# Where a fused attention and feed-forward kernel sums its weights' magnitudes, and when it prepares its sixteen extra keys

## The chip, the cores and the metric

The kernel runs on one core of a Trainium2 chip. The metric is the device time of one execution in microseconds; the time of a kernel is the median over its runs. The core's engines are TensorE (PE in the profile: matrix products and transposes; PEld is its weight load), VectorE (DVE), ScalarE (ACT), GpSimd (POOL) and SyncE (SP, which here only issues DMAs). Each engine works through its own instructions in order and waits on semaphores that others raise.

## The reference, cut to what matters

32 batches of 100 queries attend to 345 keys of their own and, in a second softmax, to 16 extra keys; then a feed-forward layer with ternary weights follows.

```python
x_ln = layernorm(x)                                   # 32 x 100 x 512
q = ln(x_ln @ Wq + bq); k = ln(y_main @ Wk + bk); v = y_main @ Wv + bv   # 16 heads of 32
k_dca = ln(y_dca @ Wkv_dca[:, :512] + b); v_dca = y_dca @ Wkv_dca[:, 512:] + b   # the last 16 rows of y
ctx = softmax(q k^T * s) v + softmax(q k_dca^T * s) v_dca
x = x + ctx @ Wo + bo
# feed-forward, each weight w of w1, w2 (512 x 1408) and w3 (1408 x 512):
step = mean(|w|);  w_ternary = clip(round(w / step), -1, 1) * step
x = x + bitlinear(silu(bitlinear(ln(x), w1)) * bitlinear(ln(x), w2), w3)
```

So every weight of the feed-forward layer has to be read once for `mean(|w|)` and a second time to be rounded, and both have to be done before the feed-forward layer starts.

## The kernel before, in words

**Stages.** A setup of some 80 us loads and splits weights (each float is kept as a high and a low part, so that a product is three matmuls) and prepares the 16 extra keys and values of all 32 batches (`..._dca`). Then the attention runs through the 32 batches as a software pipeline: while batch b makes its scores, batch b-1 finishes its context, and the keys, queries and values of b+1 and b+2 are made. The order on each engine is written out by hand in its `body(b)` (b from -3 to 34; -2 and -1 are the setup), with waits between engines. The feed-forward layer follows in 25 tiles of 128 rows.

**The magnitudes.** The three weights lie in DRAM as 12 pieces of 128 x 1408 floats. `sum_piece` on ACT (L1083) takes one piece in one activation (Abs with an accumulator, one column of `wabs`) and issues the load of the piece after next on ACT's own DMA queue. `SUMS` puts six pieces beside batch 1 and six beside batch 2. Each batch has four places on ACT, `weight_pieces(b, g)`: g = 0 stands behind the batch's first four softmaxes (of sixteen), g = 1 behind the eighth, g = 2 behind the twelfth, g = 3 behind the last; `SUMMED` gives the places two, one, two and one piece. After batch 3's turn (`WEIGHED`) PE adds the columns over the partitions and DVE makes the scales (`sum_scale`).

**The ternary chunks.** 48 chunks of 128 x 352 are rounded on ACT (`round_piece`, L1093), clipped on DVE (`clip_pieces`, L1637) and cast to fp8 on ACT (`ternary_piece`, L1099), two a batch beside batches 5 to 28: rounding at g = 1 and 3, the cast one place later.

**What follows ACT's four places.** Behind g = 0 comes `affine_k(b, 1)` (L1168), whose bank PE needs for `turn_d` (L829); behind g = 2 comes `copy_pt` (L1200), which frees the bank for PE's next transposes of probabilities (`turn_p`, L806).

**The extra keys in the setup.** DVE: `refine_dca` and `norm_dca` (L1470) in body(-2); PE: `project_dca_v` (L691) and `turn_dca` (L697) at the end of body(-2), ahead of the queries' projection `project_q` (L669 with Wq) in body(-1); ACT: `copy_dca_v`, `affine_dca` in body(0); POOL: `low_dca`. The setup also has `spread_bias_v`, `fold_bias` (a product of the values' bias with Wo, PE L705, and its sum on DVE L1479), and `low_w` of Wo (DVE L1447), for which POOL waits (`o_ready`) before it goes on to body(0).

## Time and profile before

| | us |
|---|---|
| median of 3 runs (1221.94 to 1223.54) | 1223.16 |
| the profiled execution | 1221.55 |
| its span | 1219.68 |
| first scores of batch 0 (PE) | 81.25 |
| first scores of batches 1, 2, 3 | 106.30, 144.14, 184.01 |
| first scores of batch 31 | 948.14 |

The profiled execution is 1.6 us under the median of the runs. A batch is measured from the first matmul of its scores to that of the next one's. Queries come in tiles of 125 rows, so batches repeat in fives: batch b is to be compared with b + 5, b + 10 and so on. The trace is read by the busy time of each engine in a batch, and by the idle time of PE with what ended it.

### The profile page before, as it was taken

The numbers are of one execution on the slowest core, as the hardware profiler recorded it, in microseconds if no ns is written. First come the engines' busy times: TensorE is split into PE (matmuls) and PEld (weight loads), VectorE is DVE, ScalarE is ACT, GpSimd is POOL, SyncE is SP. The second block draws the span as 40 slices with busy tenths as digits, with TensorE's granted clock in tenths as the row PEclk, the third lists the DMA queues.
The fourth block names the chain that finished last, engine by engine and source line by source line (L and its number), as shares of the span: only waits on it lengthen the run. The fifth ranks groups of instructions, "written<-read, shape, count | busy, mean of one in ns | idle before, by whom it ended". The sixth has DMA issues, their size and how long they took to land.

```text
span 1219.7 us, 28942 instructions
## 1 busy us (share of the span) xinstructions
PE 1150.0 (94%) x10276; PEld 827.7 (68%) x10276; DVE 985.8 (81%) x2065; ACT 944.6 (77%) x2418; POOL 742.2 (61%) x518
## 2 busy tenths in 40 slices
PE   6588879999999999999999999999999799999997
PEld 2256657777777777777777777777776555555554
DVE  6967657888888898888888898888886568888885
ACT  2538787788888887888888887888887668888885
POOL 2486657777777787777777787777775122222221
PEclk9889889999999999999999999999999799999999
DMA  7033331221111212221111112221100101121110
GB/s 230 35 106 119 101 107 42 51 55 37 38 46 46 50 46 54 56 50 37 37 46 46 48 48 54 58 48 38 37 19 17 66 23 52 54 69 52 66 46 35
DMA packets 81437, 69.12 MB, mean 57 GB/s; under 512 B 48280, under 2 KB 62616, under 8 KB 81304
## 3 DMA queue, kind: packets, MB, share of 16 engines
q1 hardware_dynamic: 78520, 57.67, 17.3%
q10 hardware_dynamic: 2784, 9.71, 2.6%
q8 instruction: 80, 1.31, 0.5%
...
## 4 chain that ended last, share of the span: by engine, by line
PE 83%; ACT 8%; DVE 3%; issue 2%; POOL 2%; DMA 1%; ACTq 0%; SPq 0%; DVEq 0%; POOLq 0%
PE PJ L669 31%; PE PT L806 12%; PE Z L1002 10%; PE Z L796 6%; PE CTX L821 6%; PE PJ L1026 5%; ACT Pb L1186 3%; PE CTX L839 3%; PE PJ L753 2%; PE PT L1015 2%; ACT PTs L1200 1%; POOL kr L529 1%; ACT RW L1084 1%; PE PJ L718 1%; PE CTX L1015 1%
## 5 line engine op out<-in xcount | busy, mean ns | idle before, releaser
L529 POOL TENSOR_TENSOR kr<-kvar,half 128x16 f32<-128x16 f32 (+1 forms) x96 | 318.6, 3319 | 74.1 <-DVE kvar L1537 66.7
L1186 ACT ACTIVATE Pb<-Z,nmax 100x345 f32<-100x345 f32 x512 | 279.3, 563 | 25.9 <-DVE SD L1565 22.8
L1570 DVE TENSOR_REDUCE nmax<-Z 100x2 f32<-100x690 f32 x256 | 221.5, 868 | 41.2 <-PE Z L796 41.2
L1200 ACT ACTIVATE PTs<-PT 128x400 f32<-128x400 f32 (+1 forms) x384 | 195.0, 508 | 65.7 <-PE PT L806 63.6
L806 PE MATMUL PT<-ident,Pb 100*128 100x100 f32 (+1 forms) x1536 | 208.2, 259 | 18.4 <-ACT PTs L1200 16.4
L806 PEld LDWEIGHTS PT<-ident,Pb 100*128 100x128 f32 (+1 forms) x1536 | 165.7, 149 | 74.0 <-issue 38.5
L1002 PE MATMUL Z<-W,XQT 128*128 128x512 fp8e4 (+1 forms) x600 | 127.4, 362 | 0.2 <-DVE WS L1845 0.2
L1186 ACT ACTIVATION_READ_ACCUMULATOR Pb<-Z,nmax 100x1 f32 x512 | 113.0, 221 | 0.0
L529 POOL TENSOR_TENSOR qr<-qvar,half 125x16 f32<-125x16 f32 x26 | 76.7, 2948 | 41.4 <-DVE qvar L1519 41.3
L1002 PEld LDWEIGHTS Z<-W,XQT 128*128 128x128 bf16 x600 | 58.5, 98 | 57.8 <-issue 1.7
L821 PE MATMUL CTX<-PTs,V 128*32 128x100 f32 (+1 forms) x3072 | 95.1, 257 | 0.0
L526 POOL TENSOR_TENSOR KT1low<-KF,KT1high 128x512 fp32r<-128x512 f32 (+1 forms) x48 | 58.4, 1216 | 57.8 <-DVE KT1high L1552 57.8
L526 POOL TENSOR_TENSOR KT0low<-KF,KT0high 128x512 fp32r<-128x512 f32 (+1 forms) x48 | 58.7, 1223 | 53.9 <-DVE KT0high L1552 53.9
L1530 DVE TENSOR_TENSOR Kb<-PJ,Bk 128x512 f32<-128x512 f32 (+1 forms) x96 | 65.7, 684 | 24.7 <-PE PJ L669 11.4
L627 POOL TENSOR_TENSOR fs<-fs,ones_half 128x2 f32<-128x2 f32 (+1 forms) x27 | 18.4, 681 | 106.2 <-DVE fs L1798 106.2
L821 PEld LDWEIGHTS CTX<-PTs,V 128*32 128x32 f32 (+1 forms) x3072 | 66.1, 112 | 24.1 <-issue 18.6
L529 POOL TENSOR_TENSOR fs<-fs,half 128x1 f32<-128x1 f32 (+1 forms) x52 | 32.2, 619 | 69.5 <-DVE fs L1821 69.5
L1168 ACT ACTIVATE KF<-PJ,norm 128x512 f32<-128x512 f32 (+1 forms) x96 | 72.2, 752 | 0.9 <-ACT RW L1084 0.9
L1155 ACT ACTIVATE Ksq<-Kb 128x512 f32<-128x512 f32 (+1 forms) x96 | 60.8, 634 | 11.6 <-DVE Kb L1530 11.6
L1026 PE MATMUL PJ<-W,HQT 128*128 128x512 fp8e4 x275 | 68.4, 383 | 0.0
L1845 DVE SCALAR_TENSOR_TENSOR WS<-Z,fs,SG 128x512 f32<-128x512 f32 (+1 forms) x75 | 52.6, 702 | 19.0 <-ACT SG L1375 18.2
L1542 DVE TENSOR_TENSOR Kb<-Kb,kr 128x512 f32<-128x512 f32 (+1 forms) x96 | 65.5, 682 | 1.0 <-POOL kr L529 1.0
...
## 6 DMA issues: line engine op xcount, KB each, us to landing
...
RW<-w1r ACTq DMA_DIRECT2D x4, 704.0 KB, 4.6
RW<-w2r ACTq DMA_DIRECT2D x4, 704.0 KB, 4.1
```

Of the source, the lines that this page charges most:

```text
L526: pool.tensor_tensor(dst, full, high.bitcast(F32), ALU.subtract).then_inc(ready, 1)
L529: pool.tensor_tensor(dst, src, half[0:rows, 0:n], ALU.pow).then_inc(ready, 1)
L669: mm = pe.matmul(out_, l, r, start=n == 0, stop=n == len(terms) - 1)
L796: mm = pe.matmul(S[j][0:S1, 0:SW], QT[i][r, g, S1 * (b[1] % 5):S1 * (b[1] % 5) + S1], KT[p][m][r, g, :], start=n == 0, stop=n == 2)
L806: mm = pe.transpose(PT[0:ROWS[c], j * S1:j * S1 + S1], Pb[0:S1, g % 2, j, c * P:c * P + ROWS[c]], ident[0:S1, 0:S1])
L821: mm = pe.matmul(CTX[HD * j:HD * j + HD, g * S1:g * S1 + S1], V[b[1] % 2][0:K, c, HD * h:HD * h + HD], PTs[CH * (g % 2) + c][0:K, j * S1:j ...
L1002: mm = pe.matmul(bank_[:, 0:NCOL[n]], XQT[t[1] % 2][:, c * P:c * P + P], W12[w][:, c * HID + NOFF[n]:c * HID + NOFF[n] + NCOL[n]], start=c ...
L1026: mm = pe.matmul(YB[:, :], HQT[:, k * P:k * P + P], W3[:, k * QD:k * QD + QD], start=k == 0, stop=k == HC - 1)
L1168: act.activation(KF[(b[1] + c) % 2][:, :, 0:R], src, ACT.Identity, bias=KB_, scale=KW).then_inc(kt_full, 1)
L1186: act.activation(Pb[0:S1, g % 2, j, :], S[j][0:S1, 0:MAIN], ACT.Exp, bias=nmax[:, h:h + 1], accum_out=rsum[b[1] % 2][:, h:h + 1]).then_inc ...
L1200: act.activation(PTs[CH * (g % 2) + c][0:ROWS[c], :], PT[0:ROWS[c], 0:GROUP * S1], ACT.Copy).then_inc(pt_copied, 1)
L1570: dve.tensor_reduce(nmax[:, h:h + 2], Z[0:S1, 2 * i:2 * i + 2, 0:MAIN], X, ALU.max, negate=True).then_inc(s_max, 1)
```

## The change

Four things change.

1. The sums go in 24 halves of 128 x 704. Six (`EARLY`) are loaded in the setup into the space of the ternary weights (`RAW`, of which W1 to W3 are now fp8 views) and summed on ACT in body(-1), between `copy_dca_v(0)` and `copy_dca_v(1)`. The other 18 go two a batch beside batches 0 to 8, at g = 0 and g = 2. SP issues the loads, not ACT. `WEIGHED` is batch 9.
2. The 48 ternary chunks go two a batch beside batches 11 to 22 and three a batch beside 23 to 30 (rounding at g = 1, 2, 3).
3. The extra keys: `refine_dca` and `norm_dca` move on DVE to body(-1), behind `var_q`; `turn_dca` on PE to body(-1), behind `project_q` and the first `project_k`; `affine_dca(2)`, `first_dca`, `affine_dca(3)` on ACT behind `affine_k(0, 1)`; all four `low_dca` on POOL behind `q_norm`.
4. On PE `fold_bias` moves to the end of body(-1), on DVE its sum too; `low_w` of Wo goes ahead of `low_x`, `spread_bias_v` behind `high_k(0, 2)`.

```diff
-        SUMS = {1: range(0, 6), 2: range(6, 12)}
-        WEIGHED = (0, 3)
-        TERNARY = {5 + k: (None, 2 * k, None, 2 * k + 1) for k in range(CHUNKS // 2)}
+        SUMS = {k: (EARLY + 2 * k, None, EARLY + 2 * k + 1, None) for k in range((HALVES - EARLY) // 2)}
+        WEIGHED = (0, 9)
+        TERNARY = {11 + k: (None, 2 * k, None, 2 * k + 1) for k in range(12)}
+        TERNARY.update({23 + k: (None, 24 + 3 * k, 25 + 3 * k, 26 + 3 * k) for k in range(8)})
...
 (SP)
+            def load_half(h):
+                m, k = divmod(h, 2)
+                n, c = divmod(m, 4)
+                if h >= EARLY:
+                    sp.wait_ge(f_loaded[h % 2], loads(h) - 16)
+                    need(sp, f_abs, h - 3)
+                sp.dma_start(half_place(h), raw[n][:, c * HID + k * (HID // 2):c * HID + (k + 1) * (HID // 2)]).then_inc(f_loaded[h % 2], 16)
...
             load_y((0, 1))
+            for h in range(EARLY):
+                load_half(h)
...
                     store_x1(out_tile(prev2))
+                for h in pieces(SUMS, next1):
+                    if h is not None:
+                        load_half(h)
                 load_chunks(next1)
...
 (POOL)
                     k_norm(next1, 2)
-                    if at(b, -1):
-                        low_dca(0)
-                        low_dca(1)
...
                     q_norm(tile(next1))
                     if at(b, -1):
-                        low_dca(2)
-                        low_dca(3)
+                        for t in range(DT):
+                            low_dca(t)
...
 (PE: behind project_k(next2, 0))
+                    if at(b, -1):
+                        for t in range(DT):
+                            turn_dca(t)
...
                     turn_k(next1, 2, A)
-                    if at(b, -1):
-                        fold_bias()
...
                             project_dca_v(t)
-                        for t in range(DT):
-                            turn_dca(t)
...
                     project_v(next1, 2, A)
+                    if at(b, -1):
+                        fold_bias()
...
 (ACT)
+            def sum_half(h):
+                act.wait_ge(f_loaded[h % 2], loads(h))
+                act.activation(half_place(h), half_place(h), ACT.Abs, accum_out=wabs[:, h:h + 1]).then_inc(f_abs, 1)
...
             def weight_pieces(b, g):
-                if at(b, 0) and g == 1:
-                    act.wait_ge(d_stored, 48)
-                    load_piece(0)
-                    load_piece(1)
-                if pieces(SUMS, b):
-                    for q in SUMMED[g]:
-                        sum_piece(pieces(SUMS, b)[q])
+                if pieces(SUMS, b) and pieces(SUMS, b)[g] is not None:
+                    sum_half(pieces(SUMS, b)[g])
...
                         square_dca(2)
+                        copy_dca_v(0)
+                        for h in range(EARLY):
+                            sum_half(h)
+                        copy_dca_v(1)
                         high_w(Wq, wqf, wq_centred, 2, wq_high)
                         square_dca(3)
-                        copy_dca_v(0)
+                        copy_dca_v(2)
                         rsqrt_dca()
...
 (DVE)
                     bias_q(tile(next1), B)
-                    if at(b, -1):
-                        spread_bias_v()
...
                     var_q(tile(next1))
+                    if at(b, -1):
+                        refine_dca()
+                        for t in range(DT):
+                            norm_dca(t)
...
+                    if at(b, -1):
+                        low_w(Wo, wof, wo_high, o_ready)
...
                     high_k(next1, 2)
+                    if at(b, -1):
+                        spread_bias_v()
...
                     bias_k(next2, 2, B)
                     if at(b, -2):
-                        refine_dca()
-                        norm_dca(0)
-                        norm_dca(1)
                         dve.wait_ge(bias_loaded, 16 * 4)
                         centre_bias(Bq, 3)
-                        norm_dca(2)
-                        norm_dca(3)
+                    if at(b, -1):
+                        fold_bias()
```

## Rows read from the trace of the kernel before

**Rows 1.** Windows by batch: 1, 2, 3, 6, 7, 8, 29; busy us per engine, PEclk
```profile
106.30:144.14 37.84, 30.74 (x275) 23.34 (x276) 23.73 (x48) 28.71 (x70) 22.03 (x12) 0.86 0.38 110
144.14:184.01 39.87, 31.81 (x283) 23.96 (x282) 22.49 (x47) 31.74 (x75) 24.11 (x12) 0.91 0.35 103
184.01:209.01 25.00, 24.97 (x271) 19.47 (x270) 21.16 (x44) 20.69 (x57) 16.61 (x12) 1.00 0.17 41
...
266.08:292.44 26.36, 25.75 (x275) 19.88 (x275) 22.41 (x47) 21.70 (x60) 20.69 (x12) 1.00 0.19 45
292.44:320.62 28.18, 28.10 (x282) 21.75 (x282) 25.37 (x49) 23.81 (x66) 23.57 (x12) 1.00 0.15 38
320.62:346.12 25.50, 25.45 (x271) 19.55 (x270) 22.21 (x46) 21.79 (x61) 17.95 (x12) 1.00 0.22 54
...
894.51:922.61 28.10, 28.10 (x287) 21.93 (x287) 23.08 (x48) 21.67 (x60) 22.04 (x13) 1.00 0.12 22
```

**Rows 2.** Timeline of PE, batches 1 and 2: start, us, instruction [idle before, ended by]
```profile
118.81 0.41 PE L829 MATMUL PJ<-ident,DE 100*128 100x100 f32 x2 [3.19 <-ACT KF L1168]
...
138.86 0.53 PE L806 MATMUL PT<-ident,Pb 100*128 100x100 f32 x4 [3.47 <-ACT PTs L1200]
...
158.18 0.39 PE L829 MATMUL PJ<-ident,DE 100*128 100x100 f32 x2 [3.18 <-ACT KF L1168]
...
175.97 0.53 PE L806 MATMUL PT<-ident,Pb 100*128 100x100 f32 x4 [3.10 <-ACT PTs L1200]
```

**Rows 3.** Timeline of ACT in batch 1, places g = 0 and g = 2
```profile
114.14 1.40 ACT L1084 ACTIVATE RW<-RW 128x1408 f32<-128x1408 f32 x1
...
117.97 0.78 ACT L1168 ACTIVATE KF<-PJ,norm 128x512 f32<-128x512 f32 x1 [0.47 <-ACT RW L1084]
...
134.42 1.41 ACT L1084 ACTIVATE RW<-RW 128x1408 f32<-128x1408 f32 x1
...
138.21 0.50 ACT L1200 ACTIVATE PTs<-PT 89x400 f32<-89x400 f32 x1 [0.41 <-ACT RW L1084]
```

**Rows 4.** Tile RW: each instruction on the weights, ns min/median/max
```profile
L1093 ACT ACTIVATE RW<-RW,wscale x48: 586/589/649, 251.6 to 891.9; 128x352 f32<-128x352 f32 x48
...
L1099 ACT ACTIVATE W<-RW x48: 514/534/552, 258.6 to 902.3; 128x352 fp8e4<-128x352 f32 x48
...
L1084 ACT ACTIVATE RW<-RW x12: 1365/1377/1413, 114.1 to 180.5; 128x1408 f32<-128x1408 f32 x12
L1084 ACT ACTIVATION_READ_ACCUMULATOR RW<-RW x12: 185/192/237, 115.4 to 181.8; 128x1 f32 x12
```

**Rows 5.** Timelines of the setup, DVE and then PE
```profile
39.80 2.29 DVE L1447 TENSOR_TENSOR Wqlow<-wqf,Wqhigh 128x2048 fp32r<-128x2048 f32 x1 [0.25 <-ACT Wqhigh L1104]
...
45.80 1.29 DVE L1470 TENSOR_TENSOR DK<-Z,dr 128x512 f32<-128x512 f32 x2
...
56.78 3.66 DVE L1519 TENSOR_SCALAR qvar<-qvar 125x16 f32<-125x16 f32 x1
...
65.99 0.68 DVE L1502 TENSOR_TENSOR XNTlow<-PJ,XNThigh 128x500 fp32r<-128x500 f32 x1 [1.81 <-ACT XNThigh L1144]
...
73.81 2.29 DVE L1447 TENSOR_TENSOR Wolow<-wof,Wohigh 128x2048 fp32r<-128x2048 f32 x1
...
50.41 0.47 PE L669 MATMUL PJ<-Wqhigh,XNThigh 128*125 128x512 f32 x1
...
70.63 3.63 PE L705 MATMUL CTX<-wof,Bkd 128*128 128x512 f32 x8
...
81.25 0.41 PE L796 MATMUL Z<-KT0high,QThigh 32*100 32x362 f32 x4 [1.45 <-issue]
...
87.34 0.47 PE L669 MATMUL PJ<-Wkhigh,Y0high 128*128 128x512 f32 x1 [1.92 <-POOL Y0low L526]
```

**Rows 6.** Transfers: one piece's load to landing; the setup's window 27.5 to 30 (last: GB/s)
```profile
RW<-w1r ACTq DMA_DIRECT2D x4, 704.0 KB, 4.6
...
27.50:30.00 2.50, 1.69 (x4) 0.39 (x3) 2.09 (x5) 1.20 (x2) 2.50 (x1) 1.00 0.00 0
```

More of the change, by code:

```diff
@@ L58 @@
 CHUNKS = 3 * QC * HID // CHUNK
+HALVES = 24
+EARLY = 6
 NCOL = [512, 512, HID - 1024]
@@ L94, in build @@
         QW, QB_, KW, KB_, DW, DB = (norm[:, i:i + 1] for i in range(6))
-        W12 = [sb(f"W{n}", [P, QC * HID], F8) for n in (1, 2)]
-        W3 = sb("W3", [P, HC * QD], F8)
-        wabs = sb("wabs", [P, 12])
+        RAW = [sb(f"W{n}", [P, HID]) for n in (1, 2, 3)]
+        W1, W2, W3 = (r[:, :].bitcast(F8) for r in RAW)
+        W12 = [W1, W2]
+        wabs = sb("wabs", [P, HALVES])
         wsum = sb("wsum", [P, 3])
@@ L378, in rounded_in_front, with half_place, loads @@
             return [at_[g - 1]] if at_ and at_[g - 1] is not None else []
+        def half_place(h):
+            k = h // 2 % 2 * (HID // 2)
+            if h < EARLY:
+                return RAW[h // 2][:, h % 2 * (HID // 2):(h % 2 + 1) * (HID // 2)]
+            return RW[h % 2][:, k:k + HID // 2]
+        def loads(h):
+            return 16 * (EARLY // 2 if h < EARLY else h // 2 + 1)
         def chunk_place(q):
@@ L426, in load_dca @@
                                      :, :, u, :]).then_inc(vd_loaded[p], 16)
-            def load_chunks(b):
-                for q in pieces(TERNARY, b)[1::2]:
-                    n, c = divmod(q, CHUNKS // 3)
-                    sp.wait_ge(f_abs, 12)
-                    sp.wait_ge(f_loaded[q % 2], 16 * (6 + q // 2))
-                    need(sp, f_quant, q - 3)
-                    sp.dma_start(chunk_place(q), raw[n][:, c * CHUNK:c * CHUNK + CHUNK]).then_inc(f_loaded[q % 2], 16)
+            def load_half(h):
[5 more added lines that the diff above has]
+                sp.dma_start(half_place(h), raw[n][:, c * HID + k * (HID // 2):c * HID + (k + 1) * (HID // 2)]).then_inc(f_loaded[h % 2], 16)
+            def load_chunks(b):
+                for q in pieces(TERNARY, b):
+                    if q is not None:
+                        n, c = divmod(q, CHUNKS // 3)
+                        sp.wait_ge(f_abs, HALVES)
+                        sp.wait_ge(f_loaded[q % 2], 16 * (HALVES // 2 + q // 2))
+                        need(sp, f_quant, q - 3)
+                        sp.dma_start(chunk_place(q), raw[n][:, c * CHUNK:c * CHUNK + CHUNK]).then_inc(f_loaded[q % 2], 16)
             def store_x1(t):
@@ L458, in _ @@
             load_dca((0, 0))
+            for h in pieces(SUMS, (0, 0)):
+                if h is not None:
+                    load_half(h)
             sp.wait_ge(o_ready, 1)
@@ L470, in body @@
                     store_x1(out_tile(prev2))
+                for h in pieces(SUMS, next1):
+                    if h is not None:
+                        load_half(h)
                 load_chunks(next1)
@@ L767, in turn_r @@
                 if isinstance(b[0], int) and b == WEIGHED:
-                    pe.wait_ge(f_abs, 12)
-                    pe.matmul(bk_[:, 500:512], ones[:, :], wabs[:, :], start=True, stop=True).then_inc(f_sum, 1)
+                    pe.wait_ge(f_abs, HALVES)
+                    pe.matmul(bk_[:, 480:480 + HALVES], ones[:, :], wabs[:, :], start=True, stop=True).then_inc(f_sum, 1)
             def project_o(b, t, bk_):
@@ L1075, in _ @@
                 act.dma_start(bvT[:, i, :], src).then_inc(bias_loaded, 16)
-            def load_piece(m):
-                n, c = divmod(m, 4)
-                act.dma_start(RW[m % 2][:, :], raw[n][:, c * HID:c * HID + HID]).then_inc(f_loaded[m % 2], 16)
-            def sum_piece(m):
-                act.wait_ge(f_loaded[m % 2], 16 * (m // 2 + 1))
-                act.activation(RW[m % 2][:, :], RW[m % 2][:, :], ACT.Abs, accum_out=wabs[:, m:m + 1]).then_inc(f_abs, 1)
-                act.wait_ge(f_abs, m + 1)
-                if m + 2 < 12:
-                    load_piece(m + 2)
+            def sum_half(h):
+                act.wait_ge(f_loaded[h % 2], loads(h))
+                act.activation(half_place(h), half_place(h), ACT.Abs, accum_out=wabs[:, h:h + 1]).then_inc(f_abs, 1)
             def round_piece(q):
-                m = 12 + q
-                act.wait_ge(f_loaded[m % 2], 16 * (m // 2 + 1))
+                act.wait_ge(f_loaded[q % 2], 16 * (HALVES // 2 + q // 2 + 1))
                 act.wait_ge(f_step, 1)
@@ L1246, in body @@
                     if at(b, 0):
-                        for t in (1, 2, 3):
-                            copy_dca_v(t)
+                        copy_dca_v(3)
                 if live(prev2):
@@ L1255, in body @@
                     square_k(b, 2)
-                    if at(b, 0):
-                        affine_dca(0)
-                        affine_dca(1)
                 if live(prev2):
@@ L1275, in body @@
                     if at(b, 0):
-                        affine_dca(2)
-                        first_dca()
-                        affine_dca(3)
+                        affine_dca(0)
+                        affine_dca(1)
                 if live(prev2):
@@ L1290, in body @@
                     affine_k(b, 1, B)
+                    if at(b, 0):
+                        affine_dca(2)
+                        first_dca()
+                        affine_dca(3)
                 if live(prev2):
@@ L1603, in sum_scale @@
                 dve.wait_ge(f_sum, 1)
-                then(dve.tensor_reduce(wsum[:, :], bk_[:, 500:512].rearrange("p (n c) -> p n c", c=4), X, ALU.add))
+                then(dve.tensor_reduce(wsum[:, :], bk_[:, 480:480 + HALVES].rearrange("p (n c) -> p n c", n=3), X, ALU.add))
                 then(dve.tensor_scalar(wdeq[:, :], wsum[:, :], 1.0 / (QD * HID), QUANT_EPS, ALU.mult, ALU.max))
@@ L1736, in body @@
                         var_dca(3)
-                    if at(b, -1):
-                        low_w(Wo, wof, wo_high, o_ready)
                 if live(prev):
@@ L1746, in body @@
                     high_q(next1, tile(next1))
-                    if at(b, -1):
-                        fold_bias()
                 if query(next2):
```

1 line of the change is left out of this document (removed).

## The prediction

> **What bounds the kernel now.** I read the windows by batch first, then PE's timeline with its idle times, then ACT's. From batch 3 on PE is the bound: 24.97 of 25.00 us busy in batch 3, 28.10 of 28.10 in batch 29, clock at its full level [rows 1]. Batches 1 and 2 are the exception. Batch 1 takes 37.84 us where batch 6, its like five later, takes 26.36; batch 2 takes 39.87 where batch 7 takes 28.18 [rows 1]. That is 11.48 + 11.69 = 23.2 us more. PE's timeline says why: each has two long waits for ACT, 3.19 and 3.47 us in batch 1, 3.18 and 3.10 in batch 2 [rows 2]. They stand exactly behind places g = 0 and g = 2 of ACT, where two pieces of 1408 columns lie: 114.14 to 117.97 and 134.42 to 138.21, some 3.8 us each [rows 3]. PE's granted clock falls in these batches too, to a mean of 0.86 and 0.91 of full [rows 1]; between the two levels, 2.4 and 1.2 GHz, that loses 0.14 x 37.84 + 0.09 x 39.87 = 8.9 us. So the 23.2 us are four long waits of 12.9 us, the clock that fell behind them, and shorter waits.
>
> The setup is bound by chains across engines. The queries' projection starts at 50.41 although its weight was ready at 39.80 + 2.29 = 42.1 [rows 5]: PE has `turn_dca` ahead of it, which waits for `norm_dca` on DVE.
>
> **Slack at ACT's places.** At g = 0 the pair put 3.83 us in and PE waited 3.19, so 0.64 us were free; at g = 2 it was 3.79 and 3.47, so 0.32 free [rows 2, 3]. What a batch with two ternary chunks pays is seen whole: batch 8 (two) takes 25.50, its like, batch 3 (none), 25.00; so 0.5 us, for two roundings of 0.59 and two casts of 0.53 spread over four places [rows 1, 4].
>
> **Part 1: the sums leave batches 1 and 2.** They become batches of the kind of 6 and 7 in all but the halves: **-23.2 us**. The clock belongs to this, since from batch 3 on, where PE no longer waits, it stays full [rows 1].
>
> **Part 2: two halves beside each of batches 0 to 8.** No instruction of 704 columns stands in the trace. A line through 352 columns (0.589) and 1408 (1.377) gives 0.85 us, and with the accumulator read of 0.19, less what neighbours overlap, I take 0.9 us as an estimate [rows 4]. The bounds are one rounding (0.6) and half of the pair's span (1.9). At g = 0 it exceeds 0.64 free by 0.25; at g = 2 it exceeds 0.32 by 0.6: 0.85 us a batch. Against the two chunks' 0.5 that is +0.35; over batches 1 to 8, 8 x 0.35 = **+2.8**. From below: hidden like most of the two chunks' work, or better, -0.5 a batch; from above the whole 1.8, +1.3 a batch. Batches 3 and 4 had no chunks before (+0.5 each by this count), 9 and 10 have none now (-0.5 each), so these cancel; the five short steps of `sum_scale` go from batch 4's turn to batch 10's. Batch 0 pays **+0.3**: at g = 0 no transpose of a batch before it waits, only g = 2 counts.
>
> The loads cost nothing: SP issues them where the chunks' loads stood, a whole place ahead, and a load of twice the size lands in 4.6 us [rows 6]. SP's waits in `load_half` are for halves summed a batch earlier, so nothing queues behind them. ACT loses two short issue gaps a place (0.47 and 0.41 in rows 3), which is in the 23.2.
>
> **Part 3: three chunks beside batches 23 to 30.** g = 2 now has a cast and a rounding, g = 3 too, and DVE has a third clip ahead of g = 3's softmaxes. At g = 2 some 0.5 us more come on a place whose 0.32 us are used up: +0.5. At g = 3 some 0.4 come on a place whose slack I don't know: 0 to 0.7, with the clip. I take +0.6 a batch: 8 x 0.6 = **+4.8**; from 0 (all hidden) to 1.2 (all paid). Batches 29 and 30 had no chunks: **+1.0** for their first two. The third chunk's load waits on SP until ACT's cast at g = 3. Behind it on SP stand the next batch's loads of x and y, which begin only in the next batch anyway, as the first thing that waits there is the sum `add_x`. So that wait costs nothing; if that cover is gone, x is late for `turn_x`, a third of a batch further on.
>
> **Part 4: the setup.** DVE drops `refine_dca` and four `norm_dca` (2 x 1.29, [rows 5], and some 1.5 with the wait ahead of them) from before the queries' and keys' steps: about 4.1 us earlier. PE starts `project_q` at 42.1 rather than 50.41, 8.3 earlier. The extra keys come later in turn. I went through the engines' orders by hand with the old durations (estimates, all of them): DVE is through `moments_x(0)` at 46.2 and, past the keys' steps, the split of Wv and `high_y(1)`, through `bias_q` at 50.4; `var_q` behind ACT's square ends at 52; `refine_dca` takes 1.0, so `norm_dca(0)` starts at 53 (45.80 before); four norms and four transposes in turn take DVE and PE to 56.4. ACT's eight `affine_dca` activations of 0.67 us, with `affine_k(0, 1)` and `first_dca` between them, run from 54.4 to 61, then come `high_x(1)` and, on DVE, `low_x(1)`, over at 62.5 instead of 66.67 [rows 5]. From there on PE has the same work, with `fold_bias` (3.63) now last, and DVE's 2.29 us for Wo, for which POOL waited until 76.10, now lies in its wait for `high_x` (1.81 idle) [rows 5]. First scores: about 76.0, 5.2 us earlier. But a **new wait** comes: DVE stands at its sum of `fold_bias` until PE ends it at 76.0, and behind it are queued `moments_x(1)`, `high_k(1, 0)`, `var_k(1, 2)`, `high_y(2)` and the first row maxima. The maxima so gain 2.9 us only, and `project_k(2, 0)`, which waited 1.92 us for POOL at 87.34 [rows 5], starts at about 82.9, 4.4 earlier. I take **-3.5**, nearer to the maxima. Bounds: 0 (below) and -7 (5.2 plus the 1.92 of idle).
>
> The six early halves: 2.1 MB on SP's queue behind the setup's loads, which end before 27.5; the transfers then stand at 0 GB/s [rows 6]. Three pieces' worth one by one would take 3 x 4.6 = 13.8 us; beside each other I expect them by 30, when ACT comes to them. 6 x 0.9 = 5.4 us of ACT then lie in its wait for DVE to centre Wq, which lasts to about 37.9 (ACT's copy of Wq ends just ahead of 39.80 [rows 5], and takes 1.9). That wait is what hides them; if the loads come at 36, the copy is some 4 us late, and all of part 4 is lost with it.
>
> The trace shows what a short step on DVE can meet: the second step of `var_q`, on 16 columns, took 3.66 us while POOL ran its subtractions [rows 5], nearly all of it a wait. The Trainium skill, SBUF — State Buffer, "Who interferes with whom", says that DVE and GpSimd share one pair of ports under an exclusive lock, and that the second to come is blocked for the whole instruction. The trace agrees with that row. It speaks against this change, which puts four POOL subtractions in one run behind the queries.
>
> **The sum.** -23.2 + 2.8 + 0.3 + 4.8 + 1.0 - 3.5 = -17.8 us. The profiled execution took 1221.55, so 1203.75 for it; it lies 1.6 us under the median, so **1205.4 us** for the median.
>
> **Rivals.**
> - *All hidden.* ACT's free time moves about, so that halves cost nothing (-0.5 against two chunks) and third chunks nothing: -23.2 - 4.0 + 1.0 - 3.5 = -29.7, **1193.5 us**. For it: 1.1 us of casts and 1.2 of roundings cost 0.5 together. Against it: 0.32 us free at g = 2.
> - *The setup gives nothing.* A short DVE step stuck behind POOL's four subtractions loses the same 3.5 us that it lost once before [rows 5]; or the early loads come late. **1208.9 us**. For it: the one such wait in the setup before. Against it: DVE has waits of its own there, which cover part of it. (The Trainium skill's rule on the shared ports, named above, would bring the same.)
> - *The clock stays low in batches 1 and 2*, since the setup ahead of them still has PE waiting. 8.9 us don't come back: **1214.3 us**. Against it: the clock was full in batch 3 directly behind batch 2.
> - *Slower: ACT is paid in full.* In batches 1 and 2 ACT's pieces (some 11.5 us each) cost PE 11.5 and 11.7: past its slack each us costs one. If halves (1.8) and three chunks (2.7) do so in their 17 batches, where PE waits at `turn_d` and `turn_p`: 8 x 1.3 + 1.8 + 8 x 2.2 + 1.0 = 30.8, less 23.2 and 3.5: +4.1, **1227.3 us**. It decides from (26.7 - 1.3) / 16 = 1.6 us a batch over that of a batch with two chunks. Against it: two chunks, some 2.2 us of ACT, cost 0.5.
>
> **How the numbers follow.** Forecast 0.52 (1202 to 1208.5), all hidden 0.13 (1190 to 1198), no gain in the setup 0.18 (1207 to 1212), clock 0.10 (1211 to 1217), paid in full 0.04; 0.03 for the unknown. The range 1195 to 1214 takes in the first, third, half of the clock's and part of the hidden's. About 0.2% (2.4 us) is what a measurement of this kernel can tell from no change. Faster 0.94, same 0.03, slower 0.03.
>
> **What would show it.** Batches 1 and 2 at about 27 and 28.5 us with the clock full; batches 3 to 8 within 1 us of before; batches 23 to 30 longer by 0.6, the longest waits behind g = 2; first scores at about 76 with DVE idle ahead of its sum of `fold_bias`; ACT's six early sums over by 37.9. I am wrong if batches 0 to 8 or 23 to 30 lose over 1.6 us each, or if the first scores are not earlier.

## The result, and the profile after

The changed kernel takes **1214.48 us** (median of 4, 1213.56 to 1216.64) against 1223.15: ratio 0.9933, 95% interval 0.9916 to 0.9951. That is 8.7 us faster, half of the forecast 17.8, and just above the range's end of 1214. The profiled execution took 1213.56 us, the fastest of the four; its span is 1211.7, 8.0 less than before; the working below goes by that profile.

First the windows by batch of the changed kernel, from one batch's first scores matmul to the next one's (from, to, length; busy us and instructions of PE, PEld, DVE, ACT, POOL; PE's granted clock, DMA share, GB/s): batches 0, 1, 2, 3, 6, 7, 8, 29, 30, to be laid beside [rows 1].

```profile
81.07:109.54 28.47, 23.43 (x173) 17.27 (x173) 21.74 (x44) 19.55 (x55) 21.10 (x11) 0.88 0.22 64
109.54:136.85 27.31, 26.09 (x275) 19.91 (x275) 23.68 (x48) 23.11 (x64) 22.08 (x12) 1.00 0.18 46
136.85:165.70 28.85, 28.18 (x282) 21.69 (x282) 24.01 (x47) 23.49 (x65) 23.51 (x12) 1.00 0.17 43
165.70:191.60 25.90, 25.48 (x271) 19.59 (x270) 21.86 (x44) 21.90 (x61) 17.57 (x12) 1.00 0.26 65
...
250.16:277.31 27.15, 25.95 (x275) 19.87 (x275) 21.41 (x45) 22.06 (x61) 20.62 (x12) 1.00 0.23 55
277.31:306.21 28.90, 28.21 (x282) 21.67 (x283) 23.85 (x47) 23.49 (x65) 23.51 (x12) 1.00 0.19 51
306.21:332.06 25.85, 25.45 (x271) 19.59 (x271) 21.87 (x44) 21.90 (x61) 17.53 (x12) 1.00 0.17 40
...
883.25:912.06 28.81, 28.25 (x289) 21.99 (x288) 24.21 (x50) 23.66 (x65) 22.21 (x13) 1.00 0.15 37
912.06:940.11 28.05, 25.53 (x263) 18.43 (x262) 16.11 (x34) 21.04 (x60) 11.41 (x8) 0.94 0.16 43
```

Batches 1 and 2 lost 10.5 and 11.0 us and their clock is full; batches 3 to 8 and 23 to 30 have PE waiting a little. PE's timeline says where (start, us, instruction, idle ahead and what ended it): batch 1, batch 2, and batch 24 with its third chunk.

```profile
119.01 0.39 PE L859 MATMUL PJ<-ident,DE 100*128 100x100 f32 x2 [0.15 <-ACT KF L1190]
132.57 0.53 PE L836 MATMUL PT<-ident,Pb 100*128 100x100 f32 x4 [0.47 <-ACT PTs L1222]
...
159.25 0.54 PE L836 MATMUL PT<-ident,Pb 100*128 100x100 f32 x4 [0.45 <-ACT PTs L1222]
...
766.14 0.53 PE L836 MATMUL PT<-ident,Pb 100*128 100x100 f32 x4 [0.55 <-ACT PTs L1222]
```

The waits stand where those of [rows 2] stood, behind g = 0 and g = 2, cut from over 3 us to under 0.6. A half costs ACT what the forecast took, some 0.82 us and its accumulator (view by tile, ns min/median/max):

```profile
L1110 ACT ACTIVATE RW<-RW x18: 791/824/847, 88.8 to 324.2; 128x704 f32<-128x704 f32 x18
L1110 ACT ACTIVATION_READ_ACCUMULATOR RW<-RW x18: 198/232/256, 89.5 to 324.9; 128x1 f32 x18
```

**The setup did not shorten.** PE's timeline, beside [rows 5]: the queries' projection, `project_k(1,0)`, the values, the fold of Wo (`fold_bias`), the first scores, `project_k(2,0)`.

```profile
45.73 0.79 PE L699 MATMUL PJ<-Wqhigh,XNThigh 128*125 128x512 f32 x1 [5.47 <-ACT KF L1190]
...
54.35 0.76 PE L699 MATMUL PJ<-Wkhigh,Y1high 128*128 128x512 f32 x1 [3.03 <-POOL Y1low L559]
...
67.34 0.74 PE L699 MATMUL PJ<-Wvhigh,Y0high 128*128 128x512 f32 x1 [4.33 <-DVE XNTlow L1520]
...
77.55 3.59 PE L735 MATMUL CTX<-wof,Bkd 128*128 128x512 f32 x8
81.07 0.41 PE L826 MATMUL Z<-KT0high,QThigh 32*100 32x362 f32 x4
...
88.94 0.77 PE L699 MATMUL PJ<-Wkhigh,Y0high 128*128 128x512 f32 x1 [3.71 <-POOL Y0low L559]
```

The first scores begin at 81.07 (before 81.25), batch 1 at 109.54 (before 106.30). DVE in the same stretch: the split of Wq, the queries' variance, the new place of the keys' norm, the split of Wo, x's low part, the sum of the fold, the first row maxima.

```profile
40.05 2.29 DVE L1465 TENSOR_TENSOR Wqlow<-wqf,Wqhigh 128x2048 fp32r<-128x2048 f32 x1 [0.66 <-ACT Wqhigh L1126]
...
53.09 1.15 DVE L1537 TENSOR_SCALAR qvar<-qvar 125x16 f32<-125x16 f32 x1
...
54.40 1.10 DVE L1482 TENSOR_TENSOR cmean<-cmean,dvar 128x64 f32<-128x64 f32 x1
...
56.02 1.29 DVE L1488 TENSOR_TENSOR DK<-Z,dr 128x512 f32<-128x512 f32 x2
...
60.16 2.76 DVE L1465 TENSOR_TENSOR Wolow<-wof,Wohigh 128x2048 fp32r<-128x2048 f32 x1
66.60 0.68 DVE L1520 TENSOR_TENSOR XNTlow<-PJ,XNThigh 128x500 fp32r<-128x500 f32 x1 [3.69 <-ACT XNThigh L1166]
...
81.18 0.69 DVE L1497 TENSOR_TENSOR Bo<-CTX,Bo 128x512 f32<-128x512 f32 x1 [4.07 <-PE CTX L735]
...
84.25 0.86 DVE L1588 TENSOR_REDUCE nmax<-Z 100x2 f32<-100x690 f32 x1
```

The split of Wq starts 0.25 us later than in [rows 5], so ACT's wait hid the six early halves, although the first of them was there for ACT only at 32.91 and not by 30 (first line of ACT below). DVE stands 4.07 us for PE's fold; the maxima follow the first scores by 3.2 us. In the kernel before (DVE's timeline) they followed them by 0.9:

```profile
82.14 0.86 DVE L1570 TENSOR_REDUCE nmax<-Z 100x2 f32<-100x690 f32 x1
```

ACT: the first early half, the two table loads of `rsqrt_dca`, `affine_k(0,0)` behind them, the first of the extra keys' activations, and the last pair's.

```profile
32.91 0.79 ACT L1110 ACTIVATE W<-W 128x704 f32<-128x704 f32 x1 [2.93 <-DMA W<-w1r]
...
41.00 1.28 ACT L1135 ACT_TABLE_LOAD   x1
...
43.46 1.28 ACT L1137 ACT_TABLE_LOAD   x1
...
44.92 0.76 ACT L1190 ACTIVATE KF<-PJ,norm 128x512 f32<-128x512 f32 x1
...
57.84 0.78 ACT L1152 ACTIVATE Yd<-Z,norm 128x512 f32<-128x512 f32 x1 [5.50 <-PE Z L727]
...
64.13 0.78 ACT L1152 ACTIVATE Yd<-Z,norm 128x512 f32<-128x512 f32 x1 [1.21 <-POOL KDTlow L559]
```

POOL: the keys' scale ahead of the split of y that `project_k(1,0)` waits for; three of the four subtractions on the extra keys; behind batch 0's first scores the next keys' scale and the split of y that `project_k(2,0)` waits for.

```profile
47.67 4.86 POOL L562 TENSOR_TENSOR kr<-kvar,half 89x16 f32<-89x16 f32 x1 [0.53 <-DVE kvar L1555]
52.51 1.70 POOL L559 TENSOR_TENSOR Y1low<-Yf,Y1high 128x722 fp32r<-128x722 f32 x1
...
59.36 5.90 POOL L559 TENSOR_TENSOR KDTlow<-Yd,KDThigh 128x512 fp32r<-128x512 f32 x3 [1.09 <-ACT KDThigh L1153]
...
83.37 3.73 POOL L562 TENSOR_TENSOR kr<-kvar,half 89x16 f32<-89x16 f32 x1 [0.47 <-DVE kvar L1555]
87.07 1.72 POOL L559 TENSOR_TENSOR Y0low<-Yf,Y0high 128x722 fp32r<-128x722 f32 x1
```

**Where the 8.0 us of the span come from**, stretch by stretch from the batches' starts:

| stretch | forecast | measured |
|---|---|---|
| setup and batch 0 | -3.5 + 0.3 = -3.2 | +3.2 |
| batches 1 and 2 | -23.2 + 0.7 = -22.5 | -21.6 |
| batches 3 to 8 | +1.0 + 2.1 = +3.1 | +4.3 |
| batches 9 and 10 | -1.0 | -0.2 |
| batches 23 to 28 | +3.6 | +3.1 |
| batches 29 and 30 | +2.2 | +3.2 |

The rest is equal. 6.4 of the 9.8 us between the forecast and this profile lie in the setup and batch 0. Of the 3.2 us lost there, the table below puts 2.3 in PE's idle time from 36 us on and 0.9 in its busy time.

### The profile page after: what moved, and what is told of

It reads as the page before. It is cut to its first block, busy times and chain, and to the rows that moved or that the text cites. A ratio compares the mean times of both kernels' runs of the same rounds, so it can differ in the third digit from the quotient of the medians.

```text
span 1211.7 us, 28993 instructions
## 1 busy us (share of the span) xinstructions
PE 1145.7 (95%) x10276; PEld 822.9 (68%) x10276; DVE 982.4 (81%) x2065; ACT 945.8 (78%) x2442; POOL 745.5 (62%) x518
## 4 chain that ended last, share of the span: by engine, by line
PE 75%; ACT 15%; issue 4%; DVE 3%; DMA 2%; POOL 2%; SPq 0%; ACTq 0%; POOLq 0%
PE PJ L699 29%; PE PT L836 10%; PE Z L1033 10%; ACT Pb L1208 6%; PE Z L826 5%; PE PJ L1057 5%; PE CTX L851 5%; ACT PTs L1222 3%; PE CTX L869 3%; PE PT L1046 2%; PE PJ L783 2%; ACT KF L1190 1%; DMA W<-w1r 1%; PE PJ L859 1%; PE PJ L748 1%
## 5 line engine op out<-in xcount | busy, mean ns | idle before, releaser
L836 PE MATMUL PT<-ident,Pb 100*128 100x100 f32 (+1 forms) x1536 | 205.3, 256 | 18.1 <-ACT PTs L1222 16.4
L1560 DVE TENSOR_TENSOR Kb<-Kb,kr 128x512 f32<-128x512 f32 (+1 forms) x96 | 65.4, 682 | 0.4 <-POOL kr L562 0.4
```

The source lines that it names most:

```text
L836: mm = pe.transpose(PT[0:ROWS[c], j * S1:j * S1 + S1], Pb[0:S1, g % 2, j, c * P:c * P + ROWS[c]], ident[0:S1, 0:S1])
```

## The experiments

All are edits of the changed kernel. The table has them all with that kernel and the one before: median; ratio to the kernel before on the same chip, with its interval; the profile's first scores and start of batch 1; and from the window of 36.00 to batch 1's start PE's busy time, the rest of it (idle; a few matmul records can be missing, which counts as idle, so 1 us there is near the limit) and the granted clock.

| kernel | us | ratio | scores | batch 1 | PE busy | PE idle | clock |
|---|---|---|---|---|---|---|---|
| before | 1223.15 | 1 | 81.25 | 106.30 | 50.47 | 19.83 | 0.85 |
| after | 1214.48 | 0.9933 [0.9916, 0.9951] | 81.07 | 109.54 | 51.40 | 22.14 | 0.86 |
| e2 old setup | 1209.51 | 0.9888 [0.9866, 0.9909] | 83.53 | 107.73 | 52.03 | 19.70 | 0.86 |
| e3 fold's sum late | 1210.26 | 0.9885 [0.9869, 0.9902] | 83.27 | 106.75 | 52.54 | 18.21 | 0.83 |
| e9 keys only | 1209.25 | 0.9878 [0.9855, 0.9901] | 80.66 | 106.34 | 51.30 | 19.04 | 0.85 |
| e5 x ahead of keys | 1212.55 | 0.9906 [0.9889, 0.9922] | 80.74 | 106.70 | 49.24 | 21.46 | 0.88 |
| e6 fold in the gap | 1210.70 | 0.9900 [0.9882, 0.9917] | 80.20 | 106.53 | 51.17 | 19.36 | 0.85 |
| e7 affine first | 1214.56 | 0.9929 [0.9903, 0.9954] | 83.29 | 111.77 | 54.48 | 21.29 | 0.80 |
| e4 places 1, 3 | 1208.79 | 0.9880 [0.9864, 0.9897] | 82.67 | 111.10 | 53.36 | 21.74 | 0.84 |
| e8 = e4+e5+e6 | 1202.91 | 0.9831 [0.9807, 0.9855] | 80.56 | 105.55 | 49.24 | 20.31 | 0.90 |
| e10 = e2+e4 | 1205.20 | 0.9843 [0.9823, 0.9863] | 81.48 | 107.89 | 50.60 | 21.29 | 0.88 |
| e12 = e9+e4 | 1201.51 | 0.9836 [0.9814, 0.9858] | 79.97 | 105.78 | 50.54 | 19.24 | 0.85 |
| e11 = e8+e7 | 1199.76 | 0.9815 [0.9791, 0.9839] | 78.38 | 103.39 | 46.71 | 20.68 | 0.92 |
| e13 = e11, y first | 1204.30 | 0.9845 [0.9830, 0.9859] | 81.35 | 107.87 | 52.09 | 19.78 | 0.86 |

The same matmuls take PE 46.7 to 54.5 us in that window, at granted clocks of 0.92 and 0.80. So first scores must not be compared by themselves: the idle is the better measure of an edit, and the clock is read beside it. Three pairs have the same instructions ahead of the first scores, which still differ by 1.6 us (the changed kernel and e4), 2.05 (e2 and e10) and 0.7 (e9 and e12).

The clock also makes a difference where no edit reaches. Batch 30, whose instructions are the same in the changed kernel and in all edits, takes 26.5 us in six profiles (e2, e6, e8, e9, e11, e12), 28.05 in three (the changed kernel, e4, e7) and 29.35 in four (e3, e5, e10, e13). Its windows in e8 and in e13 (the changed kernel's is above):

```profile
901.40:927.89 26.49, 23.96 (x261) 17.43 (x260) 16.11 (x34) 21.04 (x60) 11.44 (x8) 1.00 0.15 40
```

```profile
904.26:933.62 29.36, 26.83 (x263) 19.74 (x262) 16.09 (x34) 21.20 (x60) 11.42 (x8) 0.88 0.16 39
```

The columns from the profile belong to one execution of each kernel, which lies between 1.6 us below the median (e6) and 2.8 above it (e13). Differences of 1 to 2 us between two edits are therefore not told apart here.

### Which part of the setup lost

**e2, the setup's old order.** On all engines the extra keys and the fold stand again as before (shown for PE); halves, chunks and the six early halves stay.

```diff
-                    if at(b, -1):
-                        for t in range(DT):
-                            turn_dca(t)
...
                     turn_k(next1, 2, A)
+                    if at(b, -1):
+                        fold_bias()
...
                         for t in (1, 2, 3):
                             project_dca_v(t)
+                        for t in range(DT):
+                            turn_dca(t)
...
                     project_v(next1, 2, A)
-                    if at(b, -1):
-                        fold_bias()
```

> The changed kernel with its setup put back in the order of before on DVE, PE, ACT and POOL (parts 3 and 4 of the change undone); the six early halves, the eighteen halves beside the batches and the chunks stay as changed. In the changed kernel batch 1 starts at 109.54 us, 3.24 later than before (106.30), though the setup was to give 3.5 back. Theory (the new order of the setup loses): first scores at 81.2 to 81.8, batch 1 at 106.5 to 107.5, so 2 to 3 us less than the changed kernel, 1211.5 to 1212.5. Rival (the six early sums and their loads lose, not the order): batch 1 stays at 109 or later, and the time at 1214 to 1215.

Measured 1209.51, 5.0 us less than the change by the medians, and PE's idle is back at 19.70. So the setup's new order loses; the early halves, which stay, are not at fault. How much it loses is less sure: in the profile batch 1 starts 1.8 us earlier, and 1.6 of the 3.0 us that the span gains are batch 30's clock.

**e3, only DVE's sum of the fold later**, behind batch 0's first row maxima.

```diff
                     row_max(b, 0, 1)
+                if at(b, 0):
+                    fold_bias()
...
                         centre_bias(Bq, 3)
-                    if at(b, -1):
-                        fold_bias()
```

> One step moved: DVE's sum of fold_bias, at which it stands idle for 4.07 us up to 81.18, goes behind the first row maxima of batch 0. Theory (this wait holds back high_y(2), POOL's low_y(2) and with it project_k(2, 0)): DVE reaches high_y(2) at about 79 rather than 83.8, project_k(2, 0) starts at 85 to 86 rather than 88.94, PE's wait of 3.71 us ahead of it is under 1, batch 1 starts at 105.5 to 107, and the time is 3 to 4 us less than the changed kernel, about 1211. Rival (POOL's own chain or the clock holds project_k(2, 0)): it starts within 1 us of 88.9 and the time is the changed kernel's.

Measured 1210.26: one instruction put elsewhere gives 4.2 us by the medians, and in the profile batch 1 starts 2.8 us earlier. PE's idle falls by 3.9, and PE's timeline shows `project_k(2,0)`, which had waited 3.71:

```profile
87.91 0.50 PE L699 MATMUL PJ<-Wkhigh,Y0high 128*128 128x512 f32 x1 [0.41 <-DVE Qb L1529]
```

So DVE's wait is what reached PE. Behind the sum stood DVE's variance of the keys, which ended at 83.29; POOL's scale of the keys (83.37, 3.73 us) waited for it, `Y0low` stood behind that at 87.07, and PE behind `Y0low`. y's high part (`high_y`) was ready at 84.34, before POOL came to it.

**e9, only the fold's move undone**: `fold_bias` on PE and DVE, `low_w` of Wo and `spread_bias_v` in their old places; the extra keys stay behind the queries.

```diff
                     turn_k(next1, 2, A)
+                    if at(b, -1):
+                        fold_bias()
...
                     project_v(next1, 2, A)
-                    if at(b, -1):
-                        fold_bias()
```

> The changed kernel with only the fold of Wo undone: fold_bias, the split of Wo (low_w) and spread_bias_v stand on PE and DVE where they stood before; the second softmax's keys stay behind the queries, the early halves stay. It tells the new order of the keys from the new place of the fold. Theory 1 (the 6.4 us that the setup and batch 0 lost against the forecast come from DVE's wait for the fold's matmuls, with the maxima, the keys' steps and high_y queued behind it): as with the fold's sum put later, 1210 us, batch 1 starts at about 106 us. Rival (the keys behind the queries are what costs, since PE still can't start the queries' projection early and ACT's and POOL's long runs on the keys stand in front of x): 1214 us, batch 1 starts at 109.5 or later. Between 107 and 108.5 both take part.

Measured 1209.25, batch 1 at 106.34: the first theory, as far as batch 1. With e2 (1209.51) beside it the new order of the keys is worth nothing that these runs can tell, neither gain nor loss (e12 comes back to it). The fold's move is the loss.

### Why the first scores did not come earlier

**e7, ACT's `affine_k(0,0)` ahead of `rsqrt_dca`.**

```diff
                         copy_dca_v(2)
+                        affine_k(next1, 0, B)
                         rsqrt_dca()
...
-                    affine_k(b, 0, A)
+                    if not at(b, 0):
+                        affine_k(b, 0, A)
```

> The changed kernel with one step moved: ACT's affine_k(0,0), which empties the bank that the queries' projection needs, stands ahead of rsqrt_dca instead of behind it. Theory (PE's project_q(0) began at 45.73 instead of the forecast 42.1 because its bank was freed behind rsqrt_dca; but the first scores hang on the later chain through POOL's and ACT's keys): project_q begins at about 42.5, 3.2 us earlier, the first scores stay at 80 to 81 us or gain 1 us, total 1213.5 to 1214.5 us. Rival (the late start of project_q is itself what the forecast lost): first scores at 77.5 to 78, total 1211 us.

Measured 1214.56, no change. PE's timeline:

```profile
42.48 0.76 PE L699 MATMUL PJ<-Wqhigh,XNThigh 128*125 128x512 f32 x1 [1.20 <-DVE Wqlow L1467]
...
54.27 0.77 PE L699 MATMUL PJ<-Wkhigh,Y1high 128*128 128x512 f32 x1 [5.39 <-POOL Y1low L559]
```

The queries' projection starts at 42.48, where the forecast had it, and the next projection at 54.27, where it was: the 3.2 us turn into a wait for POOL's split of y. First scores at 83.29 fit neither expectation; PE's idle fell by 0.9 and its busy time rose by 3.1 at a clock of 0.80.

**e13, POOL's split of y ahead of the keys' scale** (`low_y(1)` ahead of `k_norm(0,2)`), in the kernel e11.

```diff
-                    k_norm(next1, 2)
+                    if not at(b, -1):
+                        k_norm(next1, 2)
                 if live(next2):
                     low_y(next2)
+                if live(next1):
+                    if at(b, -1):
+                        k_norm(next1, 2)
```

> The kernel with the four edits (1199.8 us), and on POOL the split of y (low_y(1)) ahead of the keys' scale k_norm(0,2), whose 4.86 us it followed. With the early queries' projection PE stood 5.39 us at project_k(1,0) for that split, in the one-edit run too, which is where the 3.2 us of the early projection went. Theory (that split is what PE waits for there, but DVE's norm of the second softmax's keys, behind the queries' variance, comes next, at 55.9): project_k(1,0) starts at some 51.5 instead of 54.3, its last matmul ends before the keys' transposes at 56.4, the first scores come 0 to 1 us earlier, total 1198.5 to 1200 us. Rival (POOL's chain sets the first scores by itself): 2.8 us come through, 1197 us. If project_k(1,0) stays at 54, the split did not hold it.

Measured 1204.30, above e11's 1199.76, which no expectation had. The ratios' intervals still touch, and of the 7.6 us between the two profiles 2.9 are batch 30 (29.36 against 26.48). PE, then DVE, then POOL:

```profile
51.78 0.76 PE L703 MATMUL PJ<-Wkhigh,Y1high 128*128 128x512 f32 x1 [2.75 <-POOL Y1low L559]
...
65.83 6.33 PE L739 MATMUL CTX<-wof,Bkd 128*128 128x512 f32 x8 [4.90 <-DVE Bkd L1499]
```

```profile
58.34 4.82 DVE L1471 TENSOR_TENSOR Wolow<-wof,Wohigh 128x2048 fp32r<-128x2048 f32 x1
```

```profile
51.59 2.90 POOL L562 TENSOR_TENSOR kr<-kvar,half 89x16 f32<-89x16 f32 x1
...
58.49 2.51 POOL L559 TENSOR_TENSOR KDTlow<-Yd,KDThigh 128x512 fp32r<-128x512 f32 x2
```

`project_k(1,0)` starts 2.5 us earlier, as the theory had it, and the whole chain runs 2 us ahead up to DVE's split of Wo. That met POOL's subtractions and took 4.82 us where e11's took 2.76; so the fold starts at 65.83, in e11 at 65.50. PE's idle fell by 0.9 in all; its busy time rose by 5.4. The fold alone took 6.33 us, in e11 (PE's timeline):

```profile
65.50 3.70 PE L735 MATMUL CTX<-wof,Bkd 128*128 128x512 f32 x8 [2.60 <-DVE Bkd L1495]
```

**e5, ACT's last two extra keys and the first chunk behind `high_x(1)`.**

```diff
                     affine_k(b, 1, B)
-                    if at(b, 0):
-                        affine_dca(2)
-                        first_dca()
-                        affine_dca(3)
...
                     high_x(tile(next1), A)
+                    if at(b, 0):
+                        affine_dca(2)
+                        first_dca()
+                        affine_dca(3)
```

> One block moved on ACT: affine_dca(2), first_dca and affine_dca(3) go behind square_k(1, 0) and high_x(1) instead of ahead of them. Theory (these steps, which wait for POOL's subtractions, hold up high_x(1), and so low_x(1) and project_v(0, 0), which PE waited 4.33 us for): high_x(1) at about 62, project_v(0, 0) at 63.5 to 64.5 rather than 67.34, first scores 2 to 3.5 us earlier than 81.07, the time 2 to 3 us less than the changed kernel, about 1212. Rival (the chain over POOL, low_dca, low_k(0, 1) and the keys' roots, sets the first scores): project_v(0, 0) earlier, but first scores within 1 us of 81.07 and no gain.

Measured 1212.55, 1.9 us less than the change, with overlapping intervals, so a gain is not shown. PE's timeline:

```profile
63.74 0.50 PE L699 MATMUL PJ<-Wvhigh,Y0high 128*128 128x512 f32 x1 [0.82 <-DVE XNTlow L1520]
...
66.95 0.53 PE L783 MATMUL PJ<-ident,Kb 89*128 89x89 f32 x4 [1.54 <-DVE Kb L1548]
...
72.40 0.63 PE L783 MATMUL PJ<-ident,Kb 128*128 128x128 f32 x4 [2.14 <-DVE Kb L1560]
```

The values' projection starts 3.6 us earlier and PE then waits twice for keys from DVE, the second of them (L1560) scaled with what POOL makes behind its subtractions. First scores 80.74: as the rival had them.

**e6, PE's fold in the idle time ahead of the values' projection**, `spread_bias_v` right behind DVE's split of Wo.

```diff
+                if at(b, -1):
+                    fold_bias()
                 if live(next1):
                     freed(...)
...
                     project_v(next1, 2, A)
-                    if at(b, -1):
-                        fold_bias()
```

> The changed kernel with PE's fold_bias moved into PE's idle of 4.33 us ahead of project_v(0,0), and spread_bias_v right behind DVE's split of Wo; DVE's sum of the fold stays at its place. Theory 1: the fold's 3.6 us of PE leave the path to the first scores, and DVE's wait of 4.07 us for it goes, since it is long done: first scores some 3 us earlier (78 us), no wait ahead of the sum, batch 1 starts at 106 us or earlier, total 1210 us or less. Rival (DVE now splits Wo and spreads the bias ahead of x's low part, and that chain, not PE, sets the first scores): first scores at 81 us as they are, DVE's wait is gone all the same, total 1212 us.

Measured 1210.70: DVE's wait is gone and the total is nearer the theory's, while first scores at 80.20 are nearer the rival's. PE waits 2.85 us for the spread bias ahead of the fold and then takes 5.40 for it, at a mean clock of 0.68:

```profile
65.60 5.40 PE L735 MATMUL CTX<-wof,Bkd 128*128 128x512 f32 x8 [2.85 <-DVE Bkd L1493]
```

### The halves' places

**e4, the halves at g = 1 and g = 3.**

```diff
-        SUMS = {k: (EARLY + 2 * k, None, EARLY + 2 * k + 1, None) for k in range((HALVES - EARLY) // 2)}
+        SUMS = {k: (None, EARLY + 2 * k, None, EARLY + 2 * k + 1) for k in range((HALVES - EARLY) // 2)}
```

> The eighteen halves at places g = 1 and g = 3 instead of 0 and 2; all else as changed. Theory (what counts is the slack at a place: 1.5 us at g = 1, 0.55 at g = 3, as batches 1 and 2 of the kernel before show it: a piece of 1.9 us at g = 1 made PE wait 0.37, one at g = 3 made it wait 1.34): a half of 0.87 us is free at g = 1 and costs 0.3 at g = 3; batches 1 to 8 are each 0.4 to 0.6 shorter than in the changed kernel, together 3 to 5 us, 1210 to 1211.5. Rival (PE pays for ACT's work wherever it stands, as ACT is late all along): batches 1 to 8 within 0.2 us each of the changed kernel, 1214 to 1215.

Measured 1208.79, 5.7 us less. Windows by batch: 1, 2, 3 and 8.

```profile
111.10:137.79 26.69, 25.97 (x275) 19.91 (x275) 23.22 (x48) 23.01 (x64) 22.09 (x12) 1.00 0.19 47
137.79:166.02 28.23, 28.02 (x283) 21.70 (x284) 23.64 (x47) 24.21 (x67) 23.21 (x12) 1.00 0.17 44
166.02:191.17 25.15, 25.12 (x272) 19.54 (x272) 21.75 (x44) 22.17 (x61) 17.57 (x12) 1.00 0.26 63
...
298.83:323.95 25.12, 25.09 (x272) 19.56 (x271) 21.43 (x45) 22.17 (x63) 17.60 (x11) 1.00 0.17 46
```

Each of batches 1 to 8 is 0.6 to 1.1 us shorter, 6.7 together. Batch 3 with two halves at g = 1 and g = 3 is 0.15 longer than without any [rows 1]: at these places a half is all but free, and at g = 0 and g = 2 two cost 0.83 us a batch more.

### Together

**e8**: the edits of e4, e5 and e6.

```diff
+        SUMS = {k: (None, EARLY + 2 * k, None, EARLY + 2 * k + 1) ...}
...
+                if at(b, -1):
+                    fold_bias()
                 if live(next1):
                     freed(...)
...
                     high_x(tile(next1), A)
+                    if at(b, 0):
+                        affine_dca(2)
+                        first_dca()
+                        affine_dca(3)
```

> Three edits of the changed kernel together: the halves at g = 1 and g = 3, fold_bias in PE's idle ahead of project_v(0,0), and ACT's last two keys and the first chunk behind high_x. Theory 1 (the costs are separate: halves at full places 5.5 to 6 us, DVE's wait 4 us, ACT's keys 1 to 2 us): 1214.5 - 5.7 - 4.2 - 1.5 = 1203 us. Rival (the two edits of the setup gain the same microseconds once): 1205 us. If it is over 1207, the halves' gain and the setup's are not separate either.

Measured 1202.91, on the first theory: the halves' gain and the setup's are separate.

**e10**: the edits of e2 and e4.

```diff
+        SUMS = {k: (None, EARLY + 2 * k, None, EARLY + 2 * k + 1) ...}
...
                         for t in (1, 2, 3):
                             project_dca_v(t)
+                        for t in range(DT):
+                            turn_dca(t)
```

> The halves at g = 1 and g = 3 of batches 0 to 8, and the setup in the order of the kernel before (keys and fold in their old places), with the six early halves kept. Theory 1 (undoing the setup's new order gives 5.0 us and the places 5.7, and they are separate): 1214.5 - 5.0 - 5.7 = 1204 us. Rival (in batch 0 the places g = 1 and g = 3 still hold the keys' work of the setup, so that part is lost): 1206 us.

Measured 1205.20, between the two, and not telling them apart.

**e12**: the edits of e9 and e4.

```diff
+        SUMS = {k: (None, EARLY + 2 * k, None, EARLY + 2 * k + 1) ...}
...
                     turn_k(next1, 2, A)
+                    if at(b, -1):
+                        fold_bias()
```

> The halves at g = 1 and g = 3, the fold of Wo in its old places on PE and DVE, the second softmax's keys behind the queries as in the change. Theory (the fold's place is the whole loss of the setup, 5 us, and the halves' places 5.7, separate): 1214.5 - 5.0 - 5.7 = 1204 us; the fold in PE's idle with the keys behind high_x (1202.9) is no more than 1.5 us better. Rival: the fold in PE's idle is worth more than its undoing, 1206 us here.

Measured 1201.51, no worse than e8: the fold in its old place is as good as in PE's idle. The rival falls. Against e10, which has the keys' old order, the median is 3.7 us lower, but the intervals overlap, and 2.9 of the 5.3 us between the profiles are batch 30. With the keys' new order batch 1 starts 2.1 us earlier here and 1.4 in e9 against e2, with 2.1 and 0.7 us less idle. So a small gain of that order is possible, and not shown.

**e11**: the edits of e8 and e7.

```diff
+        SUMS = {k: (None, EARLY + 2 * k, None, EARLY + 2 * k + 1) ...}
...
                         copy_dca_v(2)
+                        affine_k(next1, 0, B)
                         rsqrt_dca()
```

> Four edits of the changed kernel together: the halves at g = 1 and g = 3, fold_bias in PE's idle, ACT's last two keys behind high_x, and affine_k(0,0) ahead of rsqrt_dca. Against the run with the first three (1202.9 us) it tells what the early start of the queries' projection is worth where no wait for the fold stands behind it. Theory (a later chain sets the first scores): 1202 to 1203.5 us. Rival (the 3.2 us come through): 1199.7 us.

Measured 1199.76, where the rival had it. Yet its interval overlaps those of e8 and e12, and in the profile PE's idle is no less than e8's (20.68 against 20.31); what fell is PE's busy time, by 2.5 us, at a clock of 0.92 against 0.90. So that the early projection comes through is not shown. Both beat the kernel before and the changed one; two steps of the change put elsewhere (the halves, the fold) give most of it.

## Why the forecast was off

**Part 1 was right.** Batches 1 and 2 lost 21.6 us where, with their halves, 22.5 were expected, and their clock is full: the rival of the low clock is refuted. ACT was what held them; whether the shorter pieces, their spread over more batches or the loads that went to SP freed it was not tried apart.

**Part 4, the setup, is the step that failed**: +3.2 instead of -3.2 with batch 0, 6.4 of the 9.8 us of the miss. It failed twice.

- *First scores at 76.0.* They came at 81.07. The hand schedule missed, in order: the bank of `project_q`, which `affine_k(0,0)` frees behind `rsqrt_dca` and its two table loads of 1.28 us (45.73 instead of 42.1); POOL's 4.86 us for the keys' scale and then the split of y, until 54.2, for which PE waits at `project_k(1,0)` ahead of `turn_dca`; two short DVE steps of 1.15 and 1.10 us; and the last pair of ACT's keys, which waits 1.21 for POOL. So `norm_dca(0)` starts at 56.02 instead of 53, ACT's keys at 57.84 instead of 54.4, x's low part ends at 67.28 instead of 62.5. From there on the schedule holds: 13.8 us to the first scores, 13.5 expected. e7, e5 and e13 show it to be several chains at nearly the same length: taking away one (3.2, 3.6, 2.5 us) leaves PE at the next, with under 1 us less idle each time. A gain of 5.2 us by moving one chain was not to be had.
- *The new wait.* It was named with its queue, and priced wrongly: "the maxima so gain 2.9 us only" rested on first scores 5.2 us earlier. With first scores that do not move, the wait is a pure loss, of the maxima (3.2 us behind the scores instead of 0.9) and, by the keys' variance and POOL, of `project_k(2,0)`. e3 prices it alone: 3.9 us of PE's idle, 4.2 us by the medians. The bound "0 (below)" should have been the wait itself with no gain ahead of it.

The rule on the ports that DVE and GpSimd share (the Trainium skill, SBUF — State Buffer, "Who interferes with whom") bore on this. By it DVE instructions with two inputs in SBUF, as these splits are, and GpSimd instructions that read SBUF share ports under a lock, and one waits for the whole of the other's instruction. The rows agree: in e13 DVE's split of Wo took 4.82 us beside two POOL subtractions of 2.51 together, and 2.29 [rows 5] + 2.51 = 4.80; in the changed kernel three subtractions took 5.90 beside that split, and 1.5 x 2.51 + 2.29 = 6.06. That the ports are the cause was not tried by itself. But it is not what the change lost: in e3 DVE's split stands beside the subtractions as in the changed kernel and takes the same 2.76 us, and 4.2 us are back.

**Part 2: the size was right, the subtraction was not.** Two halves at g = 0 and g = 2 were put at 0.85 us a batch; e4 measures 0.83. From that 0.5 was taken off for two chunks, read from batch 8 against batch 3. It holds there: batch 8 is 0.35 longer, as forecast. In the other kinds it doesn't: batches 5, 6 and 7 are 0.95, 0.79 and 0.72 longer, and batches 9 and 10, freed of their chunks, gained 0.2 and 0.0 instead of 0.5 each. One pair of batches stood for all kinds.

**Part 3 was right**: 3.1 us over batches 23 to 28 for 3.6, the wait behind g = 2. Batch 30 is 2.5 longer at a clock of 0.94 (before 1.00), some 1.6 of it PE's busy time; that was in no term. At full clock (e8) the batch is 1.0 longer, and 1.1 was forecast, so the chunks' price held there too.

"All hidden" and "paid in full" are out. "The setup gives nothing" was nearest in kind; its mechanism (a short step behind POOL) is seen at two steps of about 1 us, and its price should not have stopped at 0.

## What to carry over

A step that is moved earlier is worth no more than the distance to the next chain that holds the same place, not the length of its own: list for each place on the bound engine all its releasers, bank frees and the other engines' queues among them, and take the next one before a gain is written down. Price a new wait as if the gain ahead of it did not come. Look which places on an engine off the bound have slack before spreading work: the same halves cost 0.83 us a batch more at two of them than at the other two. And before an edit is priced, compare a stretch that it does not touch: batch 30 alone moved by up to 2.9 us.

## What had not been expected of the chip

In stretches where PE waits often, its granted clock goes down and up between its two levels, and where the low stretches fall differs from profile to profile: the same matmuls from 36.00 to batch 1 took 46.7 to 54.5 us of PE, and batch 30, with the same instructions, 26.5, 28.05 or 29.35 us at 1.00, 0.94 and 0.88. The fold's eight matmuls took 3.70 us at a mean clock of 1.00 (e11), 5.40 at 0.68 (e6) and 6.33 at 0.58 (e13), each behind an idle time of 2.60 to 4.90 us. Executions of one kernel differ in this too: e13's five took 1201.72 us at a mean clock of 0.987 up to 1207.10 at 0.981. An edit that took 0.9 us of idle away (e13) came out 4.5 us slower by the medians; its profile has 5.4 us more busy time up to batch 1 and 2.9 us more in batch 30. What decides it is open: no run here changed the clock alone.
